# One block for the last batch's second norm, the choice and counting of experts and the first half of the shared experts

## What was changed

The last batch's second norm, the work of `route` and the first block of `shared` become one block, `shared_first`, in which every group is written out rather than looped. It begins right behind the last projection of attention. TensorE starts on the first group of shared experts as soon as the first quarter of the weights is split (they are loaded in quarters), and takes the last batch's transposes and logits between the products of groups 0 and 1, and the products that count and rank in four quarters between those of groups 1 and 2. The one-hot rows of batches 0 to 5 are made in the attention loop, one of five small VectorE steps for each tile step, from the logits of the batch before the last one finished; those of batches 6 and 7 are made in the new block. The slots and the scaled rows follow from group 2 and 3 on: two scalings in group 3, then 4, 3, 4 and 3 in groups 4 to 7, where the kernel before has them as 2 in each of groups 2 and 3 and 3 in each of groups 4 to 7.

```diff
+        with ExitStack() as scope:
+            shared_first(nc, scope, locals())
+        spare += used
         with ExitStack() as scope:
             routed(nc, scope, locals())
         with ExitStack() as scope:
-            shared(nc, scope, locals(), 1)
+            shared_last(nc, scope, locals())
...
+    expert_no, first_no = bits1[:, 0:X], work1[:, 0:TB]
...
+                pool.iota(expert_no[:, :], pattern=[[1, X]], base=0, channel_multiplier=0).then_inc(filled, 1)
+                pool.wait_ge(filled, 4)
...
+                dve.wait_ge(filled, 4)
+                dve.tensor_scalar(expert_less[:, :], expert_no[:, :], float(X), None, ALU.subtract).then_inc(zeroed, 1)
+                dve.wait_ge(zeroed, 6)
...
-                if not first:
+                if not first and not last:
...
-                for i in range(TB):
+                for i in range(2 if last else TB):
...
+            def mark_step(b, i):
+
+                lg, mine = LG[:, bass.ds(b * TB, TB), :], top[:, bass.ds(b * TB, TB)]
+                over = lambda ap: ap.rearrange("p (t o) -> p t o", o=1).broadcast_to([P, TB, X])
+                numbers = expert_less[:, :].rearrange("p (o x) -> p o x", o=1).broadcast_to([P, TB, X])
+                if i == 0:
+                    wait(dve, "lg_out", pairs(b, PB - 1))
+                else:
+                    wait(dve, "marking", b * MARK_STEPS + i)
+                apart(dve, noted, b)
+                if i == 0:
+                    ins = dve.tensor_reduce(mine, lg, AX.X, ALU.max)
+                elif i == 1:
+                    ins = dve.tensor_tensor(lg, lg, over(mine), ALU.is_equal)
+                elif i == 2:
+                    ins = dve.tensor_tensor(lg, lg, numbers, ALU.mult)
+                elif i == 3:
+                    ins = dve.tensor_reduce(first_no[:, :], lg, AX.X, ALU.min)
+                else:
+                    ins = dve.tensor_tensor(onehot[:, bass.ds(b * TB, TB), :], numbers, over(first_no[:, :]), ALU.is_equal)
+                ins.then_inc(s["marking"], 1)
...
+                    if i % 2 and i < MARK_STEPS and not last and not isinstance(b, int):
+                        mark_step(b - 2, i)
                     if i % 2 and not last:
                         k_sum(b, p + 1, i)
...
+                    if i % 2 == 0 and i < MARK_STEPS and not last and not isinstance(b, int):
+                        mark_step(b - 2, i)
                     if i % 2 == 0 and not last:
                         q_sum(b, p + 1, i)
...
+def shared_first(nc, scope, g):
+    X1, ident, gate, slot_i, score, top, onehot = (g[n] for n in ("X1", "ident", "gate", "slot_i", "score", "top", "onehot"))
+    rank, mean2, expert_less, sw_hi, sw_lo, gb = (g[n] for n in ("LG", "mean2", "expert_less", "sw_hi", "sw_lo", "gb"))
+    expert_i, parity_i, start_i, rounds_i = (g[n] for n in ("expert_i", "parity_i", "start_i", "rounds_i"))
+    h2_t, xs_d, mod_d, sw_d, SB, GB = g["h2_t"], g["xs_d"], g["mod_d"], g["sw_d"], g["SB"], g["GB"]
+    G = 4
+    NG = NT // G // 2
+    R = 3
+    SG = NT // G
+    T7 = NT - TB
+    QT = 512 // X
+    NQ = NT // QT
...
+    to_scale = [sw_raw[:, n * G * E:(n + 1) * G * E].rearrange("p (t e) -> p t e", e=E) for n in range(R)]
+    where = [sb(f"where{n}", [P, G], I32) for n in range(R)]
+
+    pT = ps("pT", [P, EC, G * P])
+    pG, pU = [ps(f"pG{n}", [P, 512]) for n in range(2)], [ps(f"pU{n}", [P, 512]) for n in range(2)]
+    pY = ps("pY", [P, G, E])
...
+    with nc.Block() as block:
+        @block.sync
+        def _(sp):
+            def load(k):
+                wait(sp, "turned", k - 1)
+                sp.dma_start(rows[k % 2][:, :, :], h2_t[:, k * G:(k + 1) * G, :]).then_inc(rows_in[k % 2], 16)
+
+            sp.dma_start(gu_all(sw_raw, 0), gu_all(sw_d, 0)).then_inc(gu_in[0], 16)
+            load(0)
+            for j in range(1, IC):
+                sp.dma_start(gu_all(sw_raw, j), gu_all(sw_d, j)).then_inc(gu_in[j], 16)
+            load(1)
+            sp.dma_start(gb[:, :, :], mod_d[:, GB, :].rearrange("(o b) e -> o b e", o=1).broadcast_to([P, B, E])).then_inc(s["gb_in"], 16)
+            for k in range(2, NG):
+                load(k)
+
+        @block.tensor
+        def _(pe):
+            def turn(k):
+                pe.wait_ge(rows_in[k % 2], k // 2 * 16 + 16)
+                wait(pe, "hs_lo", k)
+                if k == 1:
+                    wait(pe, "h2T_out", 2)
+                    wait(pe, "chosen", 2)
+                if k == 2:
+                    wait(pe, "summed_out", 2)
+                    wait(pe, "rank_out", 2)
+                if k == 3:
+                    wait(pe, "summed_out", NQ)
+                    wait(pe, "rank_out", NQ)
+                for t in range(G):
+                    for c in range(EC):
+                        mm = pe.transpose(pT[:, c, t * P:t * P + P], rows[k % 2][:, t, c * P:c * P + P], ident[:, :])
+                mm.then_inc(s["turned"], 1)
...
+            def gate_up(k, j):
+                n = j % 2
+                wait(pe, "hs_lo", k + 1)
+                wait(pe, "mul_done", chunks(k, j - 2))
+                if k == 0:
+                    wait(pe, "gu_lo", j + 1)
+                for m, out in ((0, pG[n]), (1, pU[n])):
+                    for c in range(EC):
+                        mm = mm3(pe, out[:, :], (gu(sw_hi, m, c, j), gu(sw_lo, m, c, j)), (h_hi[k % 2][:, c, :], h_lo[k % 2][:, c, :]),
+                                 c == 0, c == EC - 1)
+                mm.then_inc(s["gu_done"], 1)
+
+            def down(k, j):
+                wait(pe, "alo", chunks(k, j))
+                if k == 0:
+                    wait(pe, "dn_lo", j + 1)
+                if j == 0:
+                    wait(pe, "y_out", k)
+                for t in range(G):
+                    l = slice(t * P, t * P + P)
+                    mm = mm3(pe, pY[:, t, :], (a_hi[j % 2][:, l], a_lo[j % 2][:, l]), (dn(sw_hi, j), dn(sw_lo, j)),
+                             j == 0 and t % 2 == 0, j == IC - 1, skip_group_check=True)
+                mm.then_inc(s["down_done"], 1)
+
+            def h2_transpose(u):
+                wait(pe, "h2_done", u + 1)
+                wait(pe, "h2T_out", u)
+                for t in range(2):
+                    for c in range(EC):
+                        at = (t * EC + c) * P
+                        mm = pe.transpose(pT[:, 0, at:at + P], h2[:, 2 * u + t, c * P:c * P + P], ident[:, :])
+                mm.then_inc(s["h2_turned"], 1)
+
+            def logits(u):
+                wait(pe, "h2T_out", u + 1)
+                wait(pe, "chosen", u)
+                for t in range(2):
+                    for c in range(EC):
+                        mm = pe.matmul(pT[:, 1, t * X:(t + 1) * X], h2T[u % 2][:, t, c, :], gate[:, c, :], start=c == 0, stop=c == EC - 1)
+                mm.then_inc(s["lg_done"], 1)
+
+            def rank_and_count(q):
+                wait(pe, "made", 4)
+                wait(pe, "chosen", PB)
+                wait(pe, "summed_out", q)
+                wait(pe, "rank_out", q)
+                if q == NQ - 1:
+                    wait(pe, "marked", PB + 1)
+                rhs = onehot[:, quarter(q), :].rearrange("p t x -> p (t x)")
+                pe.matmul(pT[:, 0, :], ones[:, :], rhs, start=True, stop=True)
+                pe.matmul(pT[:, 1, :], before[:, :], rhs, start=True, stop=True).then_inc(s["counted"], 1)
+
+            def extra(k, after):
+                if (k, after) in ((0, "gu0"), (0, "gu2"), (1, "gu0"), (1, "gu1")):
+                    h2_transpose({(0, "gu0"): 0, (0, "gu2"): 1, (1, "gu0"): 2, (1, "gu1"): 3}[k, after])
+                if (k, after) in ((0, "gu1"), (0, "dn1"), (1, "dn3"), (1, "dn0")):
+                    logits({(0, "gu1"): 0, (0, "dn1"): 1, (1, "dn3"): 2, (1, "dn0"): 3}[k, after])
+                if (k, after) in ((1, "gu2"), (1, "dn1"), (2, "gu0"), (2, "dn3")):
+                    rank_and_count({(1, "gu2"): 0, (1, "dn1"): 1, (2, "gu0"): 2, (2, "dn3"): 3}[k, after])
+
+            for k in range(NG + 1):
+                if k < NG:
+                    turn(k)
+                if k:
+                    gate_up(k - 1, 3)
+                    down(k - 1, 2)
+                if k < NG:
+                    gate_up(k, 0)
+                    extra(k, "gu0")
+                if k:
+                    down(k - 1, 3)
+                    extra(k, "dn3")
+                if k < NG:
+                    gate_up(k, 1)
+                    extra(k, "gu1")
+                    down(k, 0)
+                    extra(k, "dn0")
+                    gate_up(k, 2)
+                    extra(k, "gu2")
+                    down(k, 1)
+                    extra(k, "dn1")
...
+            act.dma_start(sc[:, :, :], mod_d[B - 1:B, SB:SB + 2, :].broadcast_to([P, 2, E])).then_inc(s["sc_in"], 16)
+            for j in range(IC):
+                act.dma_start(dn(sw_raw, j), dn(sw_d, j)).then_inc(dn_in[j], 16)
+            norm2(0)
```

(196 more changed lines are left out.)

477 lines of the change are left out of this document (213 added, 264 removed).

## What the kernel has to compute

```python
sa, ca, ga, sb, cb, gb = (mod[:, 0], mod[:, 1], mod[:, 2], mod[:, 3], mod[:, 4], mod[:, 5])
...
h = _layernorm(x, axis=-1) * (1 + ca) + sa
x = x + ga * _L0_attn_ref(h, L0_attn_W_qkv, L0_attn_W_out)
h = _layernorm(x, axis=-1) * (1 + cb) + sb
x = x + gb * _L0_ffn_ref(h, ...)

# inside _L0_ffn_ref, x being the rows of h
shared_out = _swiglu(x, shared_gate_w, shared_up_w, shared_down_w)
logits = x @ gate_w
topk_ids = jnp.argmax(logits, axis=-1)
topk_val = jnp.max(logits, axis=-1)
scores = jax.nn.sigmoid(topk_val)[:, None]
xs = x * scores
tokens_per_expert = jnp.zeros((E,), jnp.int32).at[topk_ids].add(1)
order = jnp.argsort(topk_ids)
sorted_x = xs[order]
g = _grouped_mm(sorted_x, routed_gate_w, tokens_per_expert)
u = _grouped_mm(sorted_x, routed_up_w, tokens_per_expert)
d = _grouped_mm(jax.nn.silu(g) * u, routed_down_w, tokens_per_expert)
inv = jnp.argsort(order)
routed_out = d[inv]
return (shared_out + routed_out).reshape(b, s, h)
```

## Baseline

| | before |
|---|---|
| median of 3 runs | 1528.5 us (1528.04 to 1530.32) |
| the profiled execution | 1532.49 us, span in the trace 1531.0 us |
| granted TensorE clock, mean | 0.938 |
| TensorE matmuls busy | 1328.0 us (87%) |
| TensorE weight loads busy | 1121.7 us (73%) |
| VectorE busy | 722.3 us (47%) |
| ScalarE busy | 686.5 us (45%) |
| GpSimd busy | 728.7 us (48%) |

### One profiled run, no edit

One profiled execution on the slowest core, in us unless ns is written; L12 is line 12 of the kernel. 1 busy time (PEld: TensorE's weight loads), 2 busy tenths in 40 slices (PEclk: granted clock), 3 DMA queues, 4 the chain that ended last, 5 costly groups with the idle time before them and its releaser, 6 DMA issues. The chain is left out here.

```text
span 1531.0 us, 31737 instructions
## 1 busy us (share of the span) xinstructions
PE 1328.0 (87%) x10035; PEld 1121.7 (73%) x10037; DVE 722.3 (47%) x1475; ACT 686.5 (45%) x1215; POOL 728.7 (48%) x566
## 2 busy tenths in 40 slices
PE   4787889999999999627999599899999899869997
PEld 2676778887878888516887488778878678758886
DVE  3666666656565656365776322121212112115666
ACT  2565757777777777412332133232323223223332
POOL 1222535353544444430367666465564655424664
PEclk8798999999999999857999799999999999989999
DMA  6700020210202020122244534444444544423443
GB/s 204 230 2 1 22 70 22 69 61 28 89 7 82 14 75 14 35 82 83 89 163 147 190 127 138 156 144 166 151 137 140 176 150 137 137 90 96 142 140 111
DMA packets 94618, 157.63 MB, mean 103 GB/s; under 512 B 7512, under 2 KB 72536, under 8 KB 94304
## 3 DMA queue, kind: packets, MB, share of 16 engines
q1 hardware_dynamic: 59872, 99.70, 19.7%
q0 software_dynamic: 11008, 33.57, 6.8%
q10 hardware_dynamic: 23680, 23.60, 4.8%
HBM read 103.85 MB, written 52.99 MB: 102 GB/s over the span
## 5 line engine op out<-in xcount | busy, mean ns | idle before, releaser
L1459 POOL TENSOR_TENSOR w_hi<-raw,nought 128x1024 fp32r<-128x1024 f32 x64 | 121.1, 1892 | 186.1 <-DMA raw<-in_rw 173.3
L1596 DVE TENSOR_TENSOR r_prod<-r_U,r_act_g 128x512 f32<-128x512 f32 x84 | 58.1, 692 | 270.1 <-ACT r_act_g L1558 260.5
L700 POOL TENSOR_SCALAR_AFFINE_SELECT A<-A 128x1536 f32<-128x1536 f32 x64 | 102.3, 1599 | 141.6 <-ACT A L634 141.5
L1558 ACT ACTIVATE r_act_g<-r_G 128x512 f32<-128x512 f32 x84 | 50.2, 597 | 250.7 <-PE r_U L87 250.7
L1515 PE MATMUL r_D<-w_down,aT 128*128 x672 | 159.1, 380 | 1.6 <-ACT r_ys L1572 1.6
L1461 POOL TENSOR_TENSOR w_lo<-raw,w_hi 128x1024 fp32r<-128x1024 f32 x64 | 151.7, 2370 | 5.0
L1515 PEld LDWEIGHTS r_D<-w_down,aT 128*128 128x128 f32 x672 | 121.1, 190 | 15.3 <-issue 2.3
L1074 POOL DMA_INDIRECT slot_rows<-s_to_scale,s_where x64 | 71.7, 1121 | 85.7 <-DVE s_where L1225 67.7
L85 PE MATMUL r_G<-w_hi,x_lo 128*128 x168 | 76.6, 456 | 35.2 <-POOL w_lo L1461 32.4
L680 POOL TENSOR_TENSOR qz<-qT,k_sums 128x512 f32<-128x512 f32 x33 | 42.1, 1275 | 124.1 <-DVE k_sums L761 124.1
L1170 ACT ACTIVATE s_act_g<-s_pG 128x512 f32<-128x512 f32 x64 | 38.3, 599 | 133.6 <-PE s_pU L87 133.6
(11 more groups left out here) (216 smaller groups left out, 3930.9 us busy)
## 6 DMA issues: line engine op xcount, KB each, us to landing
raw<-in_rw SPq DMA_DIRECT2D x64, 512.0 KB, 5.4
w_down<-in_rw SPq DMA_DIRECT2D x32, 512.0 KB, 3.8
slot_rows<-X SPq DMA_DIRECT2D x24, 512.0 KB, 6.2
r_rows<-slot_rows ACTq DMA_DIRECT2D x44, 256.0 KB, 3.0
slot_results<-r_ys ACTq DMA_DIRECT2D x42, 256.0 KB, 3.0
X<-in_x SPq DMA_DIRECT2D x8, 1024.0 KB, 12.2
h_rows<-h POOLq DMA_DIRECT2D x32, 256.0 KB, 2.6
s_rows<-h_rows SPq DMA_DIRECT2D x16, 512.0 KB, 4.4
```

The lines of the kernel that those rows point to most:

```text
L700: pool.affine_select(out=a, in_=a, compare_op=ALU.is_ge, fill=0.0, base=0, pattern=[[0, 12], [1, P]], channel_multiplier=-1).then_inc(s["s ...
L1459: pool.tensor_tensor(w_hi[:, k, w], raw[k][:, w], nought[:, :].broadcast_to([P, W3]), ALU.add).then_inc(w_lead, 1)
L1596: dve.tensor_tensor(prod[j % 2][:, :], pU[j % 2][:, :], act_g[j % 2][:, :], ALU.mult).then_inc(s["mul_done"], 1)
```

## Timing with the edit

About level: a run takes 0.36% more time than it did.

The kernel after takes 1535.05 us (median of 7 runs, 1531.99 to 1536.55), the kernel before, run beside it, 1528.99 us (7 runs, 1527.72 to 1531.47). The ratio is 1.0036, with a 95% interval of 1.0024 to 1.0048: slower by 0.4%, where 2% faster was forecast. The two traces differ by less, 1533.5 us against 1531.0 us of span, as the profiled execution of the kernel before (1532.49 us) was longer than all 7 of these.

What follows compares the result with a forecast made beforehand. Bound by waiting between attention and the first shared product (62 us, TensorE nearly idle), then by TensorE with GpSimd's scatter close; 49 - 8 - 7 - 2 = 32 us gained, giving 1496 us, range 1484 to 1509.

Steps and rivals of the forecast that it cites:

- The gain at the start: Between attention's end and the first shared product: product 12 to 14 us behind attention's end, removing about 49 us.
- The scatter: Shared block from group 3: 64 scatters want about 99 us where TensorE has about 90 left; waits cost 7 us.
- The moved work: Shared block: last batch's transposes and logits, 4 x (1.1 + 1.9) us at low clock, and counting cost 8 us.
- The marks in attention: Attention loop: marking takes VectorE about 2.5 us a batch, counted as 2 us in all.
- The path to the other side: Full-length marks in six attention batches plus shared-block stalls lowering the clock: 35 us more, near 1532 us; slower given 0.02.

## Afterwards

### Why the prediction was wrong

The forecast was 32 us faster (1496 us, 1484 to 1509): 49 us gained ahead of the first shared product, less 8 us for work moved into the block, 7 us for the scatter and 2 us for the marks in attention. The kernel became 6 us slower (1535.05 us against 1528.99). In the traces, which differ by 2.5 us, the same terms are 47.7 us gained, less 9.0 us in attention, 19.1 us in groups 0 to 3 and 21.9 us in groups 4 to 7, which leaves 2.3 us lost. How the other 3.5 us of the medians' difference divides, no trace shows: the profiled execution of the kernel before was 3.5 us above its median.

**The main cause.** The work that had a nearly idle chip to itself was cheap to move for TensorE, but it and the scatter are long serial jobs of VectorE and GpSimd, and the block they were packed into has room for neither. The first shared product came 38.8 us earlier, and the block still ended 2.2 us later. The largest part of the loss is the scatter: its 16 jobs of four indirect DMAs take GpSimd about 6.4 us each, 102 us in all, and they began 7.7 us later than before (750.8 us for 743.1), as the slots need the last batch's experts, which were chosen by 696.2 us, among the first products, where it had been by 678.8 us. Four scalings to a group of 19 us ask for 26 us of scatter, and since VectorE waits for a free buffer in its own order of work, it holds back the shared experts' steps, for which TensorE waits. VectorE's wait for rows to scale grew from 8.2 to 22.8 us in groups 4 to 7, TensorE's wait for VectorE from 8.2 to 22.6 us, and the granted clock was 0.86 and 0.88 in groups 4 and 5, where it had been 1.00 and 0.92. With half of the scatter left out VectorE's wait for rows was nil and TensorE's for VectorE 9.4 us, groups 4 to 7 with the tail took 89.8 us instead of 110.0, and the kernel took 1512.18 us; the kernel before, cut in the same way, took 1525.29 us. So 13 us of the forecast gain were there once the scatter was short.

**The gain at the start: right in size.** The first product was put at 12 to 14 us behind attention's end, and came 14.2 us behind it; the 49 us counted were 47.7.

**The scatter: right mechanism, a third of its size.** "About 99 us where TensorE has about 90 us left", with 7 us for the waits, was measured at 102 us and 21.9 us. The length of the scatter was nearly right; the price failed. It was taken as about the difference of two totals, as if TensorE and GpSimd ran side by side from the first scatter to the block's end. With half of the scatter left out that stretch took 96.2 us, so the difference of the totals was 5.8 us. In the kernel after it took 116.2 us, and the 14.2 us more are times in which the two did not run side by side: 6.4 us in which GpSimd stood idle between its jobs because VectorE had not yet scaled the next rows (3.9 us of them behind the steps for the experts' tiles in group 5), and 7.8 us of products and VectorE's steps behind the last scatter. Nor does the scatter's end set the block's: with one scaling put straight behind the slots the last scatter was issued 11.7 us earlier (846.4 us for 858.1), but the last scaling now had 22 us of products behind it instead of 14, and the time was 1536.15 us.

**The moved work: 8 us forecast, 19.1 us measured.** It was priced by TensorE's share: 4 x (1.1 + 1.9) us at the low clock, half of that at full speed, and 2 us for the counting. That share was about right, as TensorE was busy 10.0 us longer in these groups; but it also stood idle 9.1 us longer. Leaving the last batch's transposes and logits out brought the kernel to 1532.97 us, 2 us less, which is not told apart from none (the intervals of the two ratios overlap). What was left out of the sum is VectorE. The copies of the counts (four times 0.68 us), their scan (4.42 us) and the last batch's choosing had stood outside the shared groups, and now stand between steps that TensorE waits for, ahead of the bases and slots (2.28, 3.89, 2.29 and 2.29 us), which had been there before. In group 3 TensorE was busy 19.4 of 26.2 us at a clock of 0.80, and 6.8 us of its idle time is one wait for the step of VectorE that stands straight behind the slots (2.4 us at the same place before). With 2.5 us more of VectorE's work in that chain the stretch from the start of group 2 to the first scatter took 48.4 us, for 45.8 us in the kernel after and up to 46.8 in other traces of the same steps. So it is shown that VectorE's steps there count towards the first scatter and that TensorE waits for them. How the 19.1 us divide in full between these steps, the products put in and the lower clock is open: the steps were not taken away one by one, and the same first two groups took from 45.4 to 49.1 us in different traces.

**The marks in attention: 2 us forecast, 9.0 us measured.** Each batch took about 71.7 us instead of 70.1. The sum had 2.5 us of VectorE's time for each batch, hidden but for 0.3; the trace has 3.5 us, and more beside it, as three steps were held in each of the six batches: the comparison took 1.46 us instead of 0.42, the last marking step 0.83 us instead of 0.42, and the step that makes the keys behind the comparison 2.03 us instead of 0.69, and TensorE waited for those keys. The hold of the keys, 1.3 us, is near the 1.6 us that a batch grew by, but the trace puts only 0.7 us of TensorE's idle time in a batch down to the keys, so how the growth is made up is not shown in full. That the marks are its cause is: with them taken out, attention ended at 635.3 us instead of 643.4, and no making of keys was held so. But that kernel took 1530.69 us, 4.4 us less and not 9: in the new block the same marks held up the first product of the silu by 6.0 us.

**The path to the other side came true.** It was named as marks at full length on VectorE's stretch in each of six batches, together with stalls of the crowded block that pull the clock down, 35 us more than counted, to end near 1532 us; any slower kernel was given a chance of 0.02. The marks cost 7 us more than counted, groups 0 to 3 11 us more and groups 4 to 7 15 us more, 33 us in all, with the clock at 0.80 to 0.88 in groups 3, 4, 5 and 7. So this mechanism was seen, and the chance given to it was far too low.

### What to carry to other kernels

Work moved out of an idle stretch into a full one is priced by every engine that it uses, at the places of each engine's own order where it will stand, and not by the share of the busiest engine. Where an engine waits in its own order for a slower one (a free buffer behind a scatter), the difference of their total work is only the least that it costs: add the times in which the slower one waits in its turn, and the work that stands behind its last job. And before counting a gain from an earlier start, follow the longest serial chain behind it: here choice, count, slots and scatter even began later than before (the slots 16.8 us, the scatter 7.7 us), though the products began 38.8 us earlier.

### What the runs showed of the hardware

VectorE's steps with both inputs in SBUF were held while GpSimd's steps ran. A stretch of the attention loop in the kernel after (timeline; start us, us, engine, line):

```profile
504.86 1.28 POOL L701 TENSOR_TENSOR wo_lo<-wo_gated,wo_hi 128x512 fp32r<-128x512 f32 x1 [5.79 <-ACT wo_hi L643]
504.96 1.46 DVE L782 TENSOR_TENSOR LG<-LG,top  x1
506.09 1.74 POOL L705 TENSOR_SCALAR_AFFINE_SELECT A<-A 128x1536 f32<-128x1536 f32 x1
506.35 2.03 DVE L748 SCALAR_TENSOR_TENSOR kT<-ek,rk 128x512 f32<-128x512 f32 x1
...
508.62 0.71 PE L446 MATMUL pS<-q_even_odd,kT 32*128 32x256 f32 x8 [0.67 <-DVE kT L748]
```

The comparison starts 0.1 us behind GpSimd's subtraction and ends 0.28 us behind its end, though it takes 0.42 us when alone; the keys start 0.26 us behind GpSimd's selection and end 0.55 us behind its end (506.09 + 1.74 us), though they take 0.69 us when alone. So each was hardly under way until GpSimd's step was over. In the kernel before the keys came first at this place, by 0.08 us, and then it was the other way round:

```profile
501.25 0.69 DVE L743 SCALAR_TENSOR_TENSOR kT<-ek,rk 128x512 f32<-128x512 f32 x1 [1.09 <-ACT rk L600]
501.33 2.02 POOL L700 TENSOR_SCALAR_AFFINE_SELECT A<-A 128x1536 f32<-128x1536 f32 x1
```

The keys took their 0.69 us, and the selection, 1.55 us when alone, took 2.02. A minimum over one input, the fourth marking step, was not held: it took 0.42 us in all six batches, though GpSimd's selection ran beside it each time.

```profile
522.86 1.55 POOL L705 TENSOR_SCALAR_AFFINE_SELECT A<-A 128x1536 f32<-128x1536 f32 x1 [7.61 <-ACT A L639]
523.90 0.42 DVE L786 TENSOR_REDUCE work<-LG 128x8 f32 x1
```

The Trainium skill, "SBUF — State Buffer", section "Who interferes with whom", states this as an exclusive lock on a shared pair of ports, which a VectorE step with two SBUF inputs and a GpSimd step that reads SBUF take from each other for the whole instruction, and says that a reduce does not contend. The traces agree: 1.46 for 0.42 us, 2.03 for 0.69 us, and 0.42 us for the reduce. A step so cost about three times its length here, and nine times where three steps of GpSimd followed one another (3.78 us for 0.42, with the marks moved into the block), and the delay falls on whatever stands behind it.

A plain copy of 2048 float32 elements for each partition within SBUF took VectorE 1.23 us, where a sum, a product or a reduce over as many took 2.28 to 2.29 us; the sum whose second input is read in another order than it lies took 3.89 us.
